# A graph layer with the node features stationary and 512 adjacency columns moving

## The chip, the cores and the metric

The kernel runs on one core of a Trainium2 chip. Its time is the device time of one execution in microseconds; the lower the better. A time "before" or "after" is the median of several executions. TensorE does matrix products, with a 128x128 stationary operand loaded first and a moving operand of up to 512 columns streamed through it; VectorE (DVE), ScalarE (ACT) and GpSimd (POOL) work on tiles of 128 partitions; SyncE (SP) issues most DMA transfers here. All engines run their own instruction lists and wait for one another by semaphores.

## The reference

A block of a graph network and a mixture of experts, in float32, on 4096 nodes with 256 channels:

```python
z = layernorm(x)                            # 4096 x 256
A = adj + eye(4096)                         # 4096 x 4096, not symmetric
d = rsqrt(sum(A, axis=1))                   # degrees: sums of the rows of A
A_hat = A * d[:, None] * d[None, :]
x = x + elu((A_hat @ z) @ w)                # w 256 x 256
y = layernorm(x)
logits = y @ gate_w + gate_b                # 8 experts, the best 2 of each row, softmax over these
x = x + sum over the 2 of weight * (relu(y @ w1[e] + b1[e]) @ w2[e] + b2[e])    # 256 -> 512 -> 256
```

The host only lays arrays out: `adj_in` holds 512x512 blocks of the transpose of adj, each contiguous as [128 partitions, 4, 512]; `adj_rows_in` is adj as it is.

## The kernel before, in words

The program is four pieces in a row: `graph_layer` (lines 131 to 882), `route` (the best two experts of each row, and where each row goes), `experts` (71 slots of 128 rows) and `combine`. The change is in `graph_layer` and in how two weight tensors are allocated around it.

Float32 accuracy is had from TensorE's float32r by splitting each operand into a rounded high part (ScalarE copies it to float32r) and the rest, the low part (VectorE subtracts). A product is then three matmuls: high by high, high by low, low by high. For the adjacency the two parts are made at L398 (ScalarE, 2048 elements per partition) and L586 (VectorE).

Before: x is normalised (VectorE, L533), transposed on TensorE (L769) and multiplied by w first (L781, sixteen batches of two tiles), which gives y = z w in 32 tiles. Then the product A y is taken. Its blocks are 512x512: a 128x128 piece of the transposed adjacency is stationary and one 128x256 tile of y moves (L802), 48 matmuls per block. A group of four blocks fills two strips of PSUM (four row tiles each), and VectorE adds each strip to `acc` (L581). The columns' factor d is folded into y (L419, L616), the rows' factor is applied at the end.

The order follows from the degrees. Rows come in four pairs of blocks, step t is pair t. `plan` (L46) makes for each step the blocks whose column sums are taken from the transposed adjacency that is multiplied anyway (kind BOTH: VectorE at L559 and GpSimd at L341 each fold half of a block into strips, and eight matmuls by ones, L814, sum over partitions), and the blocks whose rows must be summed ahead from the natural layout (kind DEG, 40 loads of 1 MB, 4 KB per row piece; ScalarE sums them by accumulation, L408, GpSimd halves some of them first, L327). The first step takes all 16 of its loads before any product. `raw` is a ring of four 1 MB slots; SP issues the loads in one list and waits before each until the slot's old block is used (L290 to L295). The split blocks `ar`, `al` are two deep.

In the last step every finished pair of row blocks gets the elu (exp at L431, GpSimd's max and add at L365 and L369, VectorE's min-add at L643), statistics, normalised rows (L661), transposes (L823) and logits (L833), between the products of the next pair; the last pair's comes as a tail. There the first six of sixteen expert weight matrices are also loaded and split (ScalarE L913, GpSimd L918); the others in `route`. ScalarE's square roots and exps need different tables, loaded at each change.

Of the kernel before, what the change touches and what calls it, by code (L numbers as in the profile page):

```python
# [14 lines left out]
P = 128  # L15
# [9 lines left out]
RING = 4  # L25
EARLY = 6
SUM_LAG = 3
# [13 lines left out]


DEG, BOTH, PROD = "deg", "both", "prod"


def plan():  # L46

    deg = [[(DEG, jp, t, s) for jp in range(t, NPAIR) for s in range(4)] for t in range(NPAIR)] + [[]]
    steps = []
    left = deg[0]
    for t in range(NPAIR):
        both = [(BOTH, jp, t, s) for jp in range(t) for s in range(4)]
        if t < 2:
            before = spread(both, left[:4]) + left[4:] if t else left
        else:
            before = spread(both[:-4], left) + both[-4:]  # L60
        ahead = deg[t + 1]
        now = (4, len(ahead) // 2, len(ahead), 0)[t]
        after = spread([(PROD, t, ip, s) for ip in range(t + 1) for s in range(4)], ahead[:now])
        left = ahead[now:]
        steps.append((before, after))
    return steps


def spread(pieces, others):

    out, k = [], 0
    for n, piece in enumerate(pieces):
        out.append(piece)
        while k < len(others) and (k + 1) * len(pieces) <= (n + 1) * len(others):
            out.append(others[k])
            k += 1
    return out
# [22 lines left out]
class Block:  # L100


    def __init__(self, n, kind, t, jp, ip, s, n_deg, n_both, n_prod):
        self.n, self.kind, self.t, self.jp, self.ip, self.s = n, kind, t, jp, ip, s
        self.j, self.strip, self.i = 2 * jp + s % 2, s // 2, 2 * ip + s // 2
        self.slot, self.load = n % RING, n // RING + 1
        self.multiplies = kind != DEG
        self.n_deg, self.n_both, self.n_prod = n_deg, n_both, n_prod

        self.halved = kind == DEG and ip == 0 and (jp, s) != (NPAIR - 1, 3)  # L110


def blocks_of(steps):

    out, n, n_deg, n_both, n_prod = [], 0, 0, 0, 0
    for t, parts in enumerate(steps):
        both = []
        for part in parts:
            row = []
            for kind, jp, ip, s in part:  # L120
                row.append(Block(n, kind, t, jp, ip, s, n_deg, n_both, n_prod))
                n += 1
                n_deg += kind == DEG
                n_both += kind == BOTH
                n_prod += kind != DEG
            both.append(row)
        out.append(both)
    return out


def graph_layer(nc, ctx, x, adj, adj_rows, w, gate_w, gate_b, const, rows, consts, at_const, acc, lg,
# [3 lines left out]


    steps = blocks_of(plan())
    every = [b for step in steps for part in step for b in part]
    at = {b.n: b for b in every}
    last_t = NPAIR - 1  # L140
# [7 lines left out]
    def sem(name):  # L148
        return ctx.enter_context(nc.semaphore(name))

    w1r, w1l, w2l = weights.w1r, weights.w1l, weights.w2l

    zr = w1r.rearrange("p e k f -> p (e k f)").rearrange("p (t c) -> p t c", c=C)
    zl = w1l.rearrange("p e k f -> p (e k f)").rearrange("p (t c) -> p t c", c=C)
    z = sb("z", [P, PT, C])
    raw = sb("raw", [P, RING, SUB, BW])

    parts_a = w2l.rearrange("p e k c -> p (e k c)").rearrange("p (h n a i) -> p h n a i", h=2, n=2, a=SUB)
    ar, al = parts_a[:, 0], parts_a[:, 1]

    sum_a = sb("sum_a", [P, NT, NPAIR])

    sum_v = sb("sum_v", [P, 2, 2, BW])
    sum_p = sb("sum_p", [P, 2, 2, BW])
# [3 lines left out]
    xtr = sb("xtr", [P, 2, YT * C], F32R)  # L168
    xtl = sb("xtl", [P, 2, YT * C], F32R)
    ones = sb("ones", [P, 1])  # L170
    stats = sb("stats", [P, PT, 6])
    mv = sb("mv", [P, NT, 2])
    rs = sb("rs", [P, 3, PT])
    rstd = sb("rstd", [P, NT])
    dinv = sb("dinv", [P, NT])
    gw = sb("gw", [P, KC, E])
    gb = sb("gb", [P, 1, E])

    flat = "p t c -> p (t c)"
    xe = [z[:, YT * k:YT * (k + 1), :].rearrange(flat) for k in range(2)]  # L180
    ee = [z[:, YT * (k + 2):YT * (k + 3), :].rearrange(flat) for k in range(2)]
    ee_end = ee + xe
    tail_slot = every[-4].slot
    x_end = raw[:, tail_slot, :, :]

    early = [raw[:, (tail_slot + 1 + n // 2) % RING, 2 * (n % 2):2 * (n % 2) + 2, :].rearrange("p a i -> p (a i)")
             for n in range(EARLY)]
    xh = [sum_v[:, k // 2, k % 2, :] for k in range(4)]
    xht = [sum_p[:, k // 2, k % 2, :] for k in range(4)]

    ps_prod = ps("ps_prod", [P, 2, SUB, C])
    ps_x = ps("ps_x", [P, 2, BW])
    ps_y = ps("ps_y", [P, 2, BW])
    ps_gate = ps_y[:, 0, 0:NT * E].rearrange("p (t e) -> p t e", e=E)
# [5 lines left out]
    x_loaded = [sem(f"x_loaded{i}") for i in range(NPAIR)]  # L200
    raw_loaded = [sem(f"raw_loaded{i}") for i in range(RING)]
    ones_set = sem("ones_set")
# [3 lines left out]
    var_inv = sem("var_inv")  # L206
    rstd_ready = sem("rstd_ready")
    var_root = sem("var_root")
    xn_ready = sem("xn_ready")
    xt_made = sem("xt_made")  # L210
    xt_high = sem("xt_high")
    xt_low = sem("xt_low")
    y_made = sem("y_made")
    y_high = sem("y_high")
    y_low = sem("y_low")
    summed_a = sem("summed_a")
    halved = sem("halved")
    summed_v = sem("summed_v")
    summed_p = sem("summed_p")
    folded_p = sem("folded_p")  # L220
    folded = sem("folded")
    deg_made = sem("deg_made")
    deg_inv = sem("deg_inv")
    deg_root = sem("deg_root")
# [3 lines left out]
    z_added = sem("z_added")  # L228
    a_high = sem("a_high")
    a_low = sem("a_low")  # L230
    block_done = sem("block_done")
    acc_added = sem("acc_added")
    xe_loaded = [sem(f"xe_loaded{i}") for i in range(2)]
    e_ready = sem("e_ready")
    relu_made = sem("relu_made")
    relu_added = sem("relu_added")
    x2_ready = sem("x2_ready")
    var2_inv = sem("var2_inv")
    var2_root = sem("var2_root")
    xh_ready = sem("xh_ready")  # L240
    xh_turned = sem("xh_turned")
    xht_ready = sem("xht_ready")
    logits_made = sem("logits_made")
    relu_end_made = sem("relu_end_made")
    relu_end_added = sem("relu_end_added")
    x_end_loaded = sem("x_end_loaded")
    rows_stored = [sem(f"rows_stored{i}") for i in range(4)]
    lg_ready = sem("lg_ready")

    x_pair = x.rearrange("(b t p) c -> b p t c", t=PT, p=P)  # L250
    x_v = x.rearrange("(b t p) c -> b p t c", t=YT, p=P)
    rows_v = rows.rearrange("(b t p) c -> b p t c", t=YT, p=P)
    BP = PT // YT


    adj_rows_v = adj_rows.rearrange("(b r p) (jp j) -> b jp p r j", r=2, p=P, jp=NPAIR)

    def rows_added(b):

        return [p.n_prod for p in every if p.kind == PROD and p.t == last_t][0] // 2 + b * YT // SUB + 1  # L260

    def n_both(t):

# [1227 lines left out]
```

## Time and profile before

| | |
|---|---|
| time, median of 3 | 938.73 us (934.12, 938.73, 938.75) |
| span of the profiled execution | 929.2 us, 15648 instructions |
| that execution's own time | not told apart among the three; they lie 4.9 to 9.6 us above the span |
| busy TensorE, weight loads | 726.0, 678.7 us (78%, 73%) |
| busy VectorE, ScalarE, GpSimd | 640.7, 367.9, 370.4 us (69%, 40%, 40%) |
| DMA | 165.59 MB, mean 178 GB/s |
| granted TensorE clock, mean | 0.900 |

How to read it: the span runs from the first to the last instruction of one execution. A busy share is an average over stages with different limits, so the stages are looked at one by one (rows below). Matmuls are pipelined: the time from one start to the next, not the duration of one, says how fast TensorE goes. The granted clock is 1.0 at 2.4 GHz and 0.5 at 1.2 GHz. A DMA share is that of 16 DMA engines.

### The profile page before, as it was taken

How to read it: one execution, taken by the hardware profiler on the slowest of the kernel's cores; microseconds unless marked ns; L12 is line 12 of the kernel's file. 1: busy time of each engine (PE TensorE's matmuls, PEld its weight loads, DVE VectorE, ACT ScalarE, POOL GpSimd, SP SyncE). 2: the span in 40 equal slices, each digit the busy share in tenths (PEclk: the TensorE clock that was granted, in tenths of full speed). 3: DMA queues.
4: the chain of work that ended last, by engine and by line, in shares of the span. 5: the costliest groups of instructions: out<-in, count | busy, mean ns of one | idle time of the engine just before them, and what ended most of it. 6: DMA issues, size and time to landing. Idle time of an engine off the chain costs nothing. (4 is left out here: it accounts for less than half of the span.)

```text
span 929.2 us, 15648 instructions
## 1 busy us (share of the span) xinstructions
PE 726.0 (78%) x5340; PEld 678.7 (73%) x5341; DVE 640.7 (69%) x931; ACT 367.9 (40%) x559; POOL 370.4 (40%) x260
## 2 busy tenths in 40 slices
PE   2664997998999999998999141269999999999900
PEld 2554997998999999998898141248878888888700
DVE  5997757589754899857676859945555555555546
ACT  2569676562454333443543522312222222222223
POOL 2471230037000455027764824535555555555400
PEclk9997997999999999998999555579999999999955
DMA  9679897785467554465552343222222222222169
GB/s 334 233 272 355 326 391 286 272 337 206 166 228 274 195 195 166 159 226 182 182 194 78 114 148 106 108 86 69 73 66 73 69 72 69 68 69 71 58 214 340
DMA packets 58048, 165.59 MB, mean 178 GB/s; under 512 B 5968, under 2 KB 31824, under 8 KB 49552
## 3 DMA queue, kind: packets, MB, share of 16 engines
q1 hardware_dynamic: 45872, 138.98, 41.3%
q0 software_dynamic: 7776, 21.77, 7.5%
q10 hardware_dynamic: 4352, 4.20, 1.3%
q8 instruction: 30, 0.49, 0.2%
q14 instruction: 18, 0.15, 0.0%
HBM read 147.23 MB, written 17.69 MB: 177 GB/s over the span
## 5 line engine op out<-in xcount | busy, mean ns | idle before, releaser
L802 PE MATMUL ps_prod<-w1r,w2l 128*128 128x256 f32 (+1 forms) x2048 | 378.9, 287 | 33.4 <-DVE w1l L616 19.3
L802 PEld LDWEIGHTS ps_prod<-w1r,w2l 128*128 128x128 f32 x2048 | 325.6, 195 | 35.7 <-issue 17.3
L802 PE MATMUL ps_prod<-w1l,w2l 128*128 128x256 f32 (+1 forms) x1024 | 292.6, 286 | 0.0
L586 DVE TENSOR_TENSOR w2l<-raw,w2l 128x2048 fp32r<-128x2048 f32 x64 | 155.3, 2429 | 80.4 <-ACT w2l L398 79.5
L802 PEld LDWEIGHTS ps_prod<-w1l,w2l 128*128 128x128 f32 x1024 | 199.7, 195 | 0.0
L398 ACT ACTIVATE w2l<-raw 128x2048 fp32r<-128x2048 f32 x64 | 122.4, 1913 | 167.0 <-PE ps_prod L802 167.0
L1249 POOL DMA_INDIRECT parts<-yo,dst x71 | 70.1, 987 | 116.2 <-DVE yo L1306 115.8
L1276 ACT ACTIVATE hr<-ps_ht 128x512 fp32r<-128x512 f32 x71 | 42.4, 597 | 117.6 <-PE ps_ht L1363 117.6
L1355 PE MATMUL ps_o<-w2r,hr 128*128 x284 | 85.5, 301 | 4.1 <-issue 2.5
L1241 POOL DMA_INDIRECT xg<-rows,ids x71 | 69.0, 972 | 33.3 <-PE ps_xt L1343 15.8
L1355 PE MATMUL ps_o<-w2l,hr 128*128 x284 | 80.3, 283 | 0.0
L1355 PE MATMUL ps_o<-w2r,hl 128*128 x284 | 80.2, 283 | 0.0
L341 POOL TENSOR_TENSOR sum_p<-sum_p,raw 128x1024 f32<-128x1024 f32 x18 | 57.6, 3201 | 49.5 <-DMA raw<-adj_in 49.1
L1306 DVE TENSOR_TENSOR yo<-ps_o,b2a 128x256 f32<-128x256 f32 x71 | 30.2, 425 | 64.6 <-PE ps_o L1355 64.6
L339 POOL COPY sum_p<-raw 128x1024 f32<-128x1024 f32 x6 | 8.3, 1391 | 165.1 <-DMA raw<-adj_in 165.1
L408 ACT ACTIVATE raw<-raw 128x1024 f32<-128x1024 f32 (+1 forms) x80 | 70.6, 887 | 2.2 <-DMA raw<-adj_rows_in 2.0
L1311 DVE SCALAR_TENSOR_TENSOR hl<-ps_ht,hr 128x512 fp32r<-128x512 f32 x71 | 49.1, 692 | 32.2 <-ACT hr L1276 32.2
L1332 PE MATMUL ps_h<-w1r,xgr 128*128 x142 | 62.3, 439 | 2.1 <-DVE xgl L1295 1.0
L1271 ACT ACTIVATE xgr<-ps_xt 128x256 fp32r<-128x256 f32 x71 | 27.3, 384 | 92.4 <-PE ps_xt L1343 92.4
L1355 PEld LDWEIGHTS ps_o<-w2r,hr 128*128 128x128 f32 x284 | 53.7, 189 | 11.1 <-issue 7.0
L1291 DVE TENSOR_TENSOR h<-ps_h,b1a 128x512 f32<-128x512 f32 x71 | 49.1, 692 | 17.7 <-PE ps_h L1332 16.9
L1332 PE MATMUL ps_h<-w1r,xgl 128*128 x142 | 56.6, 399 | 0.0
(151 smaller groups left out, 1243.9 us busy)
## 6 DMA issues: line engine op xcount, KB each, us to landing
raw<-adj_in SPq DMA_DIRECT2D x64, 1024.0 KB, 4.9
raw<-adj_rows_in SPq DMA_DIRECT2D x40, 1024.0 KB, 6.8
y<-parts SPq DMA_DIRECT2D x32, 256.0 KB, 8.8
b1a<-w_in SPq DMA_DIRECT2D x10, 512.0 KB, 3.5
acc<-x_in SPq DMA_DIRECT2D x4, 1024.0 KB, 11.5
rows<-sum_v SPq DMA_DIRECT2D x16, 256.0 KB, 2.4
out<-acc ACTq DMA_DIRECT2D x16, 256.0 KB, 5.8
z<-x_in POOLq DMA_DIRECT2D x12, 256.0 KB, 3.2
```

The lines of the kernel that those rows point to most:

```text
L341: pool.tensor_tensor(out, out, src, ALU.add).then_inc(summed_p, 1)
L398: act.activation(ar[:, b.n_prod % 2, :, :], raw[:, b.slot, :, :], ACT.Copy).then_inc(a_high, 1)
L408: last = act.activation(half, half, ACT.Copy, accum_out=sum_a[:, tile, b.jp:b.jp + 1])
L586: dve.tensor_tensor(al[:, k, :, :], raw[:, b.slot, :, :], ar[:, k, :, :].bitcast(F32), ALU.subtract).then_inc(a_low, 1)
L802: last = pe.matmul(ps_prod[:, strip, i, :], lhs, rhs, start=(half == 0 and i % 2 == 0 and sub == 0 and q == 0), stop=(half == 1 and sub == ...
L1241: pool.indirect_dma_start(xg[:, q % RG, :], None, rows, bass.IndirectOffsetOnAxis(ap=ids[:, q:q + 1].bitcast(U32), axis=0)).then_inc(xg_lo ...
L1249: pool.indirect_dma_start(parts, bass.IndirectOffsetOnAxis(ap=dst[:, q:q + 1].bitcast(U32), axis=0), yo[:, q % 2, :], None).then_inc(yo_st ...
L1276: act.activation(hr[:, k, :], ps_ht[:, k, :], ACT.Relu).then_inc(h_high, 1)
L1291: dve.tensor_tensor(h[:, :], ps_h[:, k, :], b1a[:, bass.ds(e, 1), :].rearrange("p e f -> p (e f)"), ALU.add).then_inc(h_ready, 1)
L1311: dve.scalar_tensor_tensor(hl[:, k, :], ps_ht[:, k, :], 0.0, hr[:, k, :].bitcast(F32), ALU.max, ALU.subtract).then_inc(h_low, 1)
L1332: last = pe.matmul(ps_h[:, k, :], lhs, rhs, start=(c == 0 and n == 0), stop=(c == KC - 1 and n == 2))
L1355: last = pe.matmul(ps_o[:, 1 - k, 0:C], lhs, rhs, start=(c == 0 and n == 0), stop=(c == KF - 1 and n == 2))
```

## The change

The order of the two matrix products is turned: M = A z is taken first, then M w. In the first product a 128x128 piece of z (normalised x times d) is stationary and 512 adjacency columns move, so a block is 24 matmuls of 512 columns instead of 48 of 256, and M comes out transposed (channels by nodes), which is the layout that the product by w needs as its stationary side. x is no longer transposed. After the last block of a row, M is split and multiplied by w in 24 matmuls of 256 columns, and relu and exp read the result from PSUM.

All degrees now come from natural rows: 64 units of 1 MB (128 rows by 2048 columns, 8 KB each), summed by ScalarE alone. GpSimd and VectorE fold nothing, and there are no matmuls by ones. The identity is added to the diagonal blocks by GpSimd. The first 8 units and x's first pair come before product 0; the other 56 are spread over the first 48 products (columns j = 0 to 5, all eight row blocks each). The last 16 products go by row block, two each (j = 6, 7), so that a row block is finished every two products. Inverse square roots are made on VectorE from an integer start and three Newton steps, so that ScalarE needs no square root. Normalising x is moved to GpSimd, normalising the new rows to ScalarE. The ring has five slots, split blocks are three deep, eight weight matrices are loaded early instead of six. x is read twice, as before.

Core of the diff (the new plan, the order on each engine, the product):

```diff
-RING = 4
-EARLY = 6
+RING = 5
+EARLY = 8
+HB = 3
+LAST = (NB - 2, NB - 1)
+LEAD = NB * (NB - len(LAST))
...
+    pairs = [(j, i) for j in range(LAST[0]) for i in range(NB)] + [(j, i) for i in range(NB) for j in LAST]
+    units = [(t, u) for t in range(NB) for u in range(2 * SUB)]
...
+    for _ in range(2 * SUB):
+        degree_unit(0)
+        n_deg += 1
+    ahead = len(units) - n_deg
+    for n_prod, (j, i) in enumerate(pairs):
+        items.append(Item(len(items), PROD, n_deg, n_prod, j=j, i=i))
+        while n_deg < len(units) and (n_deg - 2 * SUB) * (LEAD - 2) < (n_prod + 1) * ahead:
+            degree_unit(n_prod + 1)
+            n_deg += 1
...
+    z_due = {z_after[t] + 1: t for t in range(1, NB)}
+    chain_due = {z_after[t]: t for t in range(1, NB)}
+    norm_due = {z_after[2 * k - 1] + 5: k for k in range(1, NPAIR)}
+    x_due = {z_after[2 * k - 1] + 4: k for k in range(1, NPAIR)}
...
     @block.sync
...
+            if b.kind == PROD and b.n_prod in x_due:
+                k = x_due[b.n_prod]
+                sp.wait_ge(z_low, 2 * k)
+                load_pair(k)
...
     @block.gpsimd
...
+        normalise(0)
+        for b in items:
+            if b.diagonal:
+                add_diagonal(b)
+            if b.kind == PROD and b.n_prod - 2 in norm_due:
+                normalise(norm_due[b.n_prod - 2])
+            if b.n_prod >= LEAD and b.last and b.i >= 2:
+                add_rows(b.i - 2)
...
     @block.scalar
+        def sum_rows(b):
+            whole = raw[:, b.slot, :, :].rearrange("p a i -> p (a i)")
+            act.wait_ge(raw_loaded[b.slot], 16 * b.load)
+            act.activation(whole, whole, ACT.Copy, accum_out=sum_a[:, b.tile, b.half:b.half + 1]
+                           ).then_inc(summed_a, 1)
...
+        for b in items:
+            if b.kind == DEG:
+                sum_rows(b)
+                if b.n == 2 * SUB - 1:
+                    z_high_part(0)
+                continue
+            if b.n_prod >= LEAD + 2:
+                break
+            if HB <= b.n_prod < NB + HB:
+                first_copy(b.n_prod - HB)
+            a_high_part(b)
+            if b.n_prod in z_due:
+                z_high_part(z_due[b.n_prod])
...
     @block.vector
...
+        for b in products[:LEAD + 2]:
+            n = b.n_prod
+            a_low_part(b)
+            if NB <= n - 2:
+                add_block(n - 2)
+            if n in z_due:
+                z_low_part(z_due[n])
+            if n in chain_due:
+                degrees(chain_due[n])
+            if n in norm_due:
+                prepare(norm_due[n])
...
+        for i in range(NB):
+            ahead = final_products(i + 1)
+            if i:
+                whole_sum(i - 1)
+            if ahead:
+                a_low_part(ahead[0])
+            if i:
+                m_low_part(i - 1)
+            if i >= 2:
+                deviations2(i - 2)
+            if ahead:
+                a_low_part(ahead[1])
+            if i:
+                x2(i - 1)
...
     @block.tensor
+        def product(b):
+            if b.i == 0:
+                pe.wait_ge(z_low, b.j + 1)
+            pe.wait_ge(a_high, b.n_prod + 1)
...
+            for a in range(SUB):
+                for c in range(KC):
+                    out, at = ps_prod[:, b.group % 2, c, :], slice(c * P, (c + 1) * P)
+                    pe.matmul(out, zh[:, a, at], hi[:, a, :], start=b.first and a == 0, stop=False,
+                              skip_group_check=True)
+                    pe.matmul(out, zl[:, a, at], hi[:, a, :], start=False, stop=False, skip_group_check=True)
+            pe.wait_ge(a_low, b.n_prod + 1)
+            for a in range(SUB):
+                for c in range(KC):
+                    last = pe.matmul(ps_prod[:, b.group % 2, c, :], zh[:, a, c * P:(c + 1) * P], lo[:, a, :],
+                                     start=False, stop=b.last and a == SUB - 1, skip_group_check=True)
+            last.then_inc(block_done, 1)
...
+        for i in range(NB):
+            first, second = final_products(i)
+            product(first)
+            if i >= 3:
+                turn_rows(i - 3, 1)
+                row_logits(i - 3, 0)
+            if i:
+                times_w(i - 1)
+            if i >= 3:
+                row_logits(i - 3, 1)
+            product(second)
+            if i >= 2:
+                turn_rows(i - 2, 0)
```

`z_high_part(t)` on ScalarE waits for the degrees' chain of block t and for GpSimd's normalising of its pair; `first_copy` (ScalarE) takes the first product of each row block out of PSUM, `add_block` (VectorE) adds the others. `w2r` and `w2l` are both allocated after the graph layer.

## Rows read from the trace of the kernel before

**Rows 1.** Five stretches: length; PE, PEld, DVE, ACT, POOL busy us; PEclk, DMA share, GB/s

```profile
0.00:87.70 87.70, 40.77 (x256) 35.04 (x257) 71.24 (x168) 47.81 (x114) 36.02 (x20) 0.92 0.84 295
87.70:506.50 418.80, 394.83 (x3220) 392.33 (x3221) 309.76 (x314) 202.25 (x227) 145.59 (x75) 0.97 0.62 227
506.50:548.20 41.70, 17.16 (x94) 16.03 (x92) 26.23 (x45) 16.31 (x25) 20.67 (x11) 0.56 0.35 119
548.20:607.90 59.70, 11.10 (x68) 7.92 (x68) 55.48 (x75) 17.35 (x20) 28.97 (x13) 0.50 0.37 123
607.90:929.20 321.30, 262.15 (x1704) 227.40 (x1704) 178.05 (x332) 84.21 (x174) 139.10 (x142) 0.92 0.31 101
```

**Rows 2.** Waits (us in total, times, longest): the whole span, then 120 to 200 us

```profile
ACT w2l L398 <- PE ps_prod L802: 167.0, 51, 9.9
...
PE ps_prod L802 <- DVE w1l L616: 8.6, 1, 8.6
```

**Rows 3.** Timeline of TensorE at 160 us (start, us): one round of three matmuls

```profile
159.79 0.28 PE L802 MATMUL ps_prod<-w1l,w2l 128*128 128x256 f32 x1
160.15 0.28 PE L802 MATMUL ps_prod<-w1l,w2l 128*128 128x256 f32 x1
```

**Rows 4.** Timeline of TensorE, 512-column matmuls, at the lower and the full clock

```profile
613.17 0.63 PE L1332 MATMUL ps_h<-w1l,xgr 128*128 x1
613.60 0.63 PE L1332 MATMUL ps_h<-w1r,xgl 128*128 x1
...
701.39 0.39 PE L1332 MATMUL ps_h<-w1r,xgl 128*128 x1
701.62 0.40 PE L1332 MATMUL ps_h<-w1r,xgr 128*128 x1
```

**Rows 5.** Two stretches of busy DMA, columns as in rows 1

```profile
0.00:25.00 25.00, 6.96 (x36) 6.39 (x37) 14.98 (x49) 5.19 (x7) 7.37 (x8) 1.00 0.97 339
100.00:150.00 50.00, 41.45 (x335) 41.36 (x334) 35.99 (x34) 37.70 (x56) 14.18 (x5) 0.90 0.93 358
```

**Rows 6.** One line's instructions: ns min/median/max, first and last start, shapes

```profile
L398 ACT ACTIVATE w2l<-raw x64: 1892/1917/1921, 81.9 to 491.6; 128x2048 fp32r<-128x2048 f32 x64
...
L408 ACT ACTIVATE raw<-raw x80: 617/1041/1060, 26.7 to 308.6; 128x1024 f32<-128x1024 f32 x50, 128x512 f32<-128x512 f32 x30
...
L408 ACT ACTIVATION_READ_ACCUMULATOR raw<-raw x80: 182/187/208, 27.2 to 309.6; 128x1 f32 x80
...
L586 DVE TENSOR_TENSOR w2l<-raw,w2l x64: 2241/2292/4484, 83.8 to 493.5; 128x2048 fp32r<-128x2048 f32 x64
...
L419 ACT ACTIVATE w1r<-z,dinv x32: 492/494/508, 83.7 to 387.4; 128x256 fp32r<-128x256 f32 x32
...
L581 DVE TENSOR_TENSOR acc<-ps_prod,acc x26: 1210/1217/1220, 105.3 to 506.5; 128x1024 f32<-128x1024 f32 x26
```

**Rows 7.** Timeline of VectorE: statistics of eight tiles, two chained small operations

```profile
8.53 2.70 DVE L515 BATCH_NORM_STATS2 stats<-acc 128x6 f32<-128x256 f32 x8
...
140.11 0.17 DVE L504 TENSOR_TENSOR rs<-rs 128x8 f32<-128x8 f32 x1 [0.27 <-ACT rs L413]
140.32 0.17 DVE L505 TENSOR_TENSOR rs<-rs 128x8 f32<-128x8 f32 x1
```

**Rows 8.** GpSimd's instructions of two lines, columns as in rows 6

```profile
L365 POOL TENSOR_SCALAR acc<-acc,dinv x24: 1129/1214/3695, 414.1 to 494.1; 128x256 f32<-128x256 f32 x24
...
L918 POOL TENSOR_TENSOR w2l<-b1a,w2r x8: 2345/2840/3323, 558.9 to 594.0; 128x1024 fp32r<-128x1024 f32 x8
```

**Rows 9.** Timeline of TensorE at 506 us: transposed rows and logits

```profile
506.08 1.03 PE L823 MATMUL ps_x<-consts,sum_v 128*128 128x128 f32 x8
507.36 1.95 PE L833 MATMUL ps_y<-gw,sum_p 128*128 128x8 f32 x16 [0.25 <-ACT sum_p L444]
```

**Rows 10.** GpSimd's low parts in the tail (timeline), one VectorE line of routing (as rows 6)

```profile
520.38 15.19 POOL L918 TENSOR_TENSOR w1l<-raw,w1r 128x1024 fp32r<-128x1024 f32 x6
...
L1099 DVE TENSOR_TENSOR hot_r<-lane_b,pos_b x8: 1210/1214/3374, 570.8 to 600.9; 128x1024 bf16<-128x1024 bf16 x8
```

More of the change, by code:

```diff
@@ L40 @@
 WIDTHS = dict(ident=P, before=P, lane=P, tile=SLOTS, expert=E, step=NT, column=CW, row=1)
-DEG, BOTH, PROD = "deg", "both", "prod"
-def plan():
[L52 to L66, printed above, removed]
@@ L69, in spread, with __init__ @@
[L69 to L77, printed above, removed]
+RING = 5
[3 more added lines that the diff above has]
+LEAD = NB * (NB - len(LAST))
+ZS = 4
+PB = SUB * C
+MAGIC = float(0x5F3759DF)
+DEG, PROD = "deg", "prod"
+class Item:
+    def __init__(self, n, kind, n_deg, n_prod, t=0, unit=0, j=0, i=0):
+        self.n, self.kind, self.n_deg, self.n_prod = n, kind, n_deg, n_prod
+        self.slot, self.load = n % RING, n // RING + 1
+        self.t, self.tile, self.half = t, t * SUB + unit // 2, unit % 2
+        self.j, self.i = j, i
+        self.diagonal = kind == PROD and j == i
+        self.group = n_prod if n_prod < LEAD else LEAD + (n_prod - LEAD) // len(LAST)
+        self.first = n_prod < LEAD or j == LAST[0]
+        self.last = n_prod < LEAD or j == LAST[-1]
@@ L97, in step @@
         self.eng.wait_ge(self.sem, self.n)
[L100 to L128, printed above, removed]
 def graph_layer(nc, ctx, x, adj, adj_rows, w, gate_w, gate_b, const, rows, consts, at_const, acc, lg,
                 weights):
[L137 to L140, printed above, removed]
+    items, z_after = plan()
+    products = [b for b in items if b.kind == PROD]
+    z_due = {z_after[t] + 1: t for t in range(1, NB)}
+    chain_due = {z_after[t]: t for t in range(1, NB)}
+    norm_due = {z_after[2 * k - 1] + 5: k for k in range(1, NPAIR)}
+    x_due = {z_after[2 * k - 1] + 4: k for k in range(1, NPAIR)}
     def sb(name, shape, dt=F32):
@@ L521, in variances, with statistics @@
+        def statistics(tiles):
+            for k, tile in enumerate(tiles):
+                last = dve.bn_stats(stats[:, k, :], tile)
             step(last)
-            step(dve.tensor_scalar(rs[:, 2, :], mv[:, t * PT:(t + 1) * PT, 1], EPS, None, ALU.add))
-            dve.reciprocal(rs[:, 0, :], rs[:, 2, :]).then_inc(inv, 1)
-        def deviations(t, root):
-            dve.wait_ge(root, t + 1)
-            newton(rstd[:, t * PT:(t + 1) * PT], rs[:, 2, :], rs[:, 1, :], rs[:, 0, :], rstd_ready)
@@ new lines, in statistics, with deviations, prepare @@
+            step(last)
+        def deviations(where, width):
+            step(dve.tensor_scalar(rs[:, 0, 0:width], mv[:, 0:width, 1], EPS, None, ALU.add))
+            step(inverse_root(rstd[:, where[0], where[1]], rs[:, 0, 0:width], width))
+            return dve.scalar_tensor_tensor(nmr[:, where[0], where[1]], mv[:, 0:width, 0], -1.0,
+                                            rstd[:, where[0], where[1]], ALU.mult, ALU.mult)
+        def prepare(k):
+            dve.wait_ge(x_loaded[k], 16)
+            statistics([xs[:, t, :] for t in range(PT)])
+            deviations((0, slice(0, PT)), PT).then_inc(nmr_ready, 1)
```

883 lines of the change are left out of this document (312 added, 571 removed).

## The prediction

> **What bounds the kernel now.** I read the stretches first, then the instruction times, then the waits. The program is a row of stages that hardly overlap [rows 1]: an opening to 87.7 us in which TensorE is busy less than half of the time, 418.8 us of adjacency products, a tail of 41.7 us to the start of routing, routing 59.7, experts and combine 321.3. The change touches the first three; the last two have to be done in either kernel. In the product stage TensorE is the bound: 394.8 of 418.8 us busy, while the DMA engines run at a share of 0.62, and ScalarE's largest wait is for TensorE to free a split block [rows 2]. A product of one 512x512 block is 48 matmuls of 256 columns; three of them take 0.36 us [rows 3], so a block is 5.76 us at the full clock, 64 blocks 369, and the stage adds 50 us of waits and half clock (6.54 us per block). In the opening DMA is busy 0.84 of the time: 40 loads for the degrees' natural rows run beside x's transposes and x@w, and the first product waits for all 16 loads of its first step and for the eight tiles of x@w before it.
>
> **The change part by part.**
>
> *The matmuls.* A block becomes 24 matmuls of 512 columns. The expert stage has that width (w1 moves, 512 columns): 0.23 us from one start to the next [rows 4]. So 24 x 0.233 = 5.6 us a block, 64 blocks 358: only 11 us less than now. The wide moving operand alone is worth about 1%; what matters is what else moves.
>
> *The opening.* Transposes of x and x@w leave it. Product 0 now needs x's first pair and degrees of 512 rows: x (1 MB) and 8 natural loads of 1 MB. First bytes at about 2 us. The first 25 us move 339 GB/s at a share of 0.97, that is 350 when busy, 3.0 us for an x load [rows 5]. For 8 KB rows I take the stretch 100 to 150: 358 GB/s at 0.93, 385 when busy, 2.72 us a unit; by the wall 2.93 [rows 5]. The ring has five slots in place of four, so I take 2.8. Then 2 + 3 + 8 x 2.8 + 0.8 (constants) = 28.2. ScalarE's last sum: 2048 elements with a sum are not shown; the bounds are 1.92 (a copy of 2048) and 2.46 (two of 1024 at 1.04, each with a readout of 0.19), and I take 2.1, near the copy [rows 6]. Twelve chained small VectorE operations at 0.2 [rows 7] are 2.4 (the integer ones among them are not shown; I take them like the others, at most twice that), z's high parts 4 x 0.49, its low parts about as long: product 0 starts at about 37, not at 87.7. GpSimd's normalising of x (8 x 1.21 [rows 8]) starts at about 12 and is hidden by the loads.
>
> *The lead (48 products, 56 more natural loads).* Natural loads rise from 40 to 64, so 128 units of 1 MB are moved in place of 104. Up to the last unit of the lead that is 2 + 112 x 2.8 + 4 x loads of 3.0 + 1.6 for the small ones = 330 us. TensorE wants 37 + 48 x 5.6 = 306 and 2 for a cold start. ScalarE has 48 x 1.92 + 56 x 2.1 + 28 x 0.49 + 8 copies of about 1.05 = 232, VectorE 48 x 2.29 + 40 x 1.22 + 28 x about 0.5 + 35 of small chains and statistics = 207 [rows 6, 7]: both hidden. So DMA takes TensorE's place as the bound, 2.17 units a product, 6.0 us. The page on DMA of the Trainium skill (DMA: Bandwidth & Descriptors, section Specifications) puts HBM's limit for a core at about 358 GB/s; the trace's stretch has just that by the wall but more when busy, and by the rule the lead would be 14 us longer, 912 in all.
>
> Waits that the lead adds: SP stands before x loads 1 to 3 until z of the tile pair before is split, and all later blocks stand behind it; the load order puts that some two products late, so I cost it at nothing (at most 2 us each). ScalarE's z for blocks 2, 4, 6 waits for GpSimd's normalising, begun some 6 us after the statistics' turn and 10 to 14 us long; the plan's due times leave three products between for blocks 2 and 4 but two for block 6, so ScalarE, with the splits and sums behind it, stands there for 2 (low part) + 6 (statistics) + 12 (normalising) - 2 products of 6.0 = 8 us, of which split blocks in hand cover 2: I add 6 (between nothing, if TensorE has three blocks in hand, and 10). The diagonal, now added by GpSimd (four 128x128 pieces, between 0 and 4 x 1.13, by the 256-wide row [rows 8]), delays 6 splits; the ring covers it. From the last lead unit, product 47 needs split 1.92, low part 2.29, the PSUM sum queued behind it 1.22, its matmuls 5.6: 11. It ends at 330 + 6 + 11 = 347.
>
> *The last 16 products.* DMA has 16 units and x again, well below TensorE. For each of eight row blocks TensorE has two products 11.2, times w 24 x 0.12 = 2.9, turned rows 8 x 0.13 and logits 16 x 0.12 [rows 9]: 17.1. The other engines' chain of one block (sum 1.2, split on ScalarE 1.1, low part 1.2, times w, relu and exp 8 x 0.49, GpSimd's add 2.3 to 2.8 [rows 8], min-add 1.2, eight small steps of statistics) ends 18.4 us after the block's last product, one block later: 1.3 us late at VectorE, before a low part that waits for ScalarE till later anyway, so TensorE keeps 17.1. With the first block's missing parts: 11.2 + 7 x 17.1 - 6 = 125, so the last product ends at 472, where it is 506.5 now.
>
> *The tail.* The same kind of chain: sum, split, times w, relu and exp, x2, 13 chained operations, rows, logits. Square roots, and the table loads around them, go. Eight early weights instead of six: GpSimd's low parts, 6 in 15.19 us now [rows 10], become 8 x 2.56 = 20.5, and they start only when ScalarE's copies for them begin, behind elu and turned rows, about 17 us after the last product. The stage ends with the last of them, 17 + 20.5 + 1 = 39 (now 41.7). The logits themselves should be there at 32 to 35; if small VectorE operations stand behind GpSimd's as they do now, at 40 to 45. Routing starts at 511, 37 us before 548.2.
>
> *Routing.* Two weight pieces fewer are split beside its VectorE chain; one operation of that chain takes 3.37 us at most, beside GpSimd, and 1.21 at least [rows 10], so 2 x 2.15 = 4 us less.
>
> Sum: 929.2 - 37 - 4 = 888 of span. The three times (934.12 to 938.75) lie 4.9 to 9.6 above the profiled span, and the median 9.5; with that the forecast is 897 against 938.73, 4.4% faster. Its own range is 880 to 915.
>
> **The rivals.**
>
> B, TensorE stays the bound: units flow as fast as TensorE takes them. For it: the full-busy rate already gives 2.72, and five slots with 8 KB rows may give more. Against it: no stretch of 50 us has held it. Then the lead ends at 308 + 6, 33 us sooner: 864.
>
> C, the ring doesn't keep DMA full: units at 2.93, as by the wall now [rows 5], 15 us; the last blocks' chain shows through at 19 us each in place of 17.1, 13 us; GpSimd's low parts slow the tail's chained VectorE operations, 4 us. 929. For it: the stage before loses 50 us to such waits with more slack in DMA. Against it: split blocks are three deep now, not two, and no stage waits for all its degrees at once.
>
> D, slower: TensorE, no longer the bound, waits a little in every product, its clock falls to 1.2 GHz and it becomes the bound again. At the lower clock a 512-column matmul takes 0.43 [rows 4], a product 10.3, the lead 37 + 48 x 10.3 = 531 in place of 347: 1081. It decides from about 10 of the 48 products on (41.7 us of gain over 10.3 - 6.0). For it: the trace has the clock at 0.90 in the stretch with one wait of 8.6 us for z [rows 2, 5]. Against it: in the opening TensorE is busy 40.8 of 87.7 us and the granted clock is still 0.92 [rows 1], and the lead's gaps are about 0.4 us each. The Trainium skill (TensorE: Matmul & The Clock Gate, section HAM oscillation) tells of kernels whose short bursts between transfers fall back to the low clock at each wait, which would be this case; by the opening's clock the trace doesn't agree.
>
> E, the new layout buys nothing on TensorE: if 512 columns cost twice 256, a product is 5.76. The lead hides that and the last 16 products lose 2.6: 900, inside the forecast's range.
>
> **How the numbers follow.** A (with E) 0.50, B 0.20, C 0.21, D 0.06, another mishap that costs more than is won 0.03. The predicted time is A's. The range takes in B (864, less 4 for a shorter tail) and C (929, and 6 for its waits): 860 to 935; D and half of the edges are left out. Within 0.5%, about what a measurement can tell from no change, means 934 to 943.4. Faster by more: A, B and all but 0.03 of C, 0.88; same 0.03; slower 0.09.
>
> **What would show it.** First product at 35 to 40 us; from 45 to 330 us a DMA share of 0.93 or more with TensorE's clock near 1.0 and gaps below 1 us in each product (B: DMA share below 0.9 and no gaps; D: clock 0.5); one wait of ScalarE for GpSimd's third normalising; 512-column matmuls 0.23 apart; last product at 460 to 485; 16 to 18 us for each of the last row blocks; routing starting at 500 to 520 and lasting 54 to 57. The prediction is wrong if the lead ends outside 310 to 365, or if the tail is longer than now.

## Result, and the profile after

The kernel after the change takes 913.26 us (median of four runs, 910.33 to 915.11), the kernel before 937.16 in the same comparison (934.12 to 938.75). The ratio is 0.9735, 95% interval 0.9706 to 0.9763: 2.6% faster. The forecast was 897; the measured time lies inside its range and inside the likeliest case's own range, but the gain is 24 us where 42 were forecast.

These are the stretches of the kernel after, which answer to [rows 1] (length; busy time of PE, PEld, DVE, ACT, POOL; granted clock, DMA share, GB/s). They end at product 0's start, at the ends of products 47 and 63, at routing's start and at its end.

```profile
0.00:36.20 36.20, 0.00 (x0) 0.01 (x1) 10.18 (x47) 20.91 (x23) 6.19 (x16) 1.00 0.96 387
36.20:331.30 295.10, 273.93 (x1153) 220.27 (x1154) 203.07 (x289) 221.47 (x198) 32.76 (x44) 0.98 0.96 386
331.30:489.80 158.50, 133.10 (x675) 116.12 (x674) 82.92 (x165) 72.22 (x111) 22.76 (x15) 0.89 0.32 119
489.80:535.60 45.80, 16.90 (x96) 15.13 (x94) 27.43 (x45) 19.16 (x31) 20.90 (x10) 0.62 0.32 115
535.60:593.00 57.40, 11.10 (x68) 7.91 (x68) 51.26 (x75) 14.17 (x17) 24.20 (x13) 0.50 0.32 110
593.00:913.30 320.30, 261.95 (x1704) 227.54 (x1704) 177.85 (x332) 84.19 (x174) 137.59 (x141) 0.92 0.32 101
```

The reader should hold the five lengths against the forecast's sum. Opening and lead end at 331.3 (forecast 347, 15.7 early); the last 16 products take 158.5 (125, 33.5 late); the tail 45.8 (39, 6.8 late); routing 57.4 (55.7); experts and combine 320.3 (321.3). The errors sum to 25, which is 913.3 less 888.

The lead is bound as was forecast: DMA share 0.96 with TensorE's clock at 0.98, and only two stretches of 6 to 7 us at the lower clock (from about 95 and 272 us, each from within a gap of TensorE, of 4.75 and 3.54 us). The last 16 products are not: TensorE is busy 133 of 158 us, the DMA engines only 0.32, and the granted clock is 0.89. Who makes it wait? Here is SyncE's issue list in the kernel after, one period of that stage with the other engines beside it (timeline: start, us, engine, line, what; in brackets the idle time before it and what ended it):

```profile
397.16 2.40 POOL L302 TENSOR_TENSOR acc<-r,xs 128x1024 f32<-128x1024 f32 x1 [21.04 <-ACT r L364]
...
399.58 0.38 SPq L250 DMA_DIRECT2D xs<-x_in  x1
...
400.01 0.51 SPq L254 DMA_DIRECT2D rows<-xh  x1
400.56 2.03 SPq L243 DMA_DIRECT2D raw<-adj_in  x2
...
402.77 1.22 DVE L509 TENSOR_TENSOR acc<-ps_prod,acc 128x1024 f32<-128x1024 f32 x1
...
408.14 1.91 ACT L334 ACTIVATE w1l<-raw 128x2048 fp32r<-128x2048 f32 x1 [5.28 <-DMA raw<-adj_in]
409.96 1.04 ACT L356 ACTIVATE mh<-acc 128x1024 fp32r<-128x1024 f32 x1
...
412.29 1.22 DVE L514 TENSOR_TENSOR ml<-acc,mh 128x1024 fp32r<-128x1024 f32 x1
...
413.57 0.58 PE L613 MATMUL ps_out<-wr,mh 128*128 128x256 f32 x1 [4.64 <-DVE ml L514]
...
419.10 1.57 ACT L364 ACTIVATE r<-ps_out,dinv 128x256 f32<-128x256 f32 x4 [1.01 <-PE ps_out L613]
...
420.81 2.40 POOL L302 TENSOR_TENSOR acc<-r,xs 128x1024 f32<-128x1024 f32 x1 [21.25 <-ACT r L364]
```

It is a closed loop. GpSimd's x + relu ends at 399.56. Only then may SyncE reload x for a later row block into the buffer that is now free (L250, at 399.58). The adjacency loads (L243) stand behind that in the same list and start at 400.56, although DMA is two thirds idle. ScalarE gets them at 408.14. Its split of the finished sum (L356) stands behind the block's split in ScalarE's list; the sum itself was there at 403.99 (L509). Then come the low part, w's matmuls at the lower clock, relu at 419.10, and GpSimd's next add at 420.81: a period of 23.7 us, of which 2.4 are the add, 8.6 the loads, 5.4 the splits, 5.5 w, 1.7 relu. The forecast had 17.1. Of SyncE's waits before the expert stage this one is the largest (us over the whole span, times, longest):

```profile
SPq L250 <- POOL acc L302: 130.1, 6, 27.9
```

The stores of finished rows (L254) stand in the same place of the list, but their three waits (42.8 us) all fall after the last adjacency load, so they hold none back. TensorE loses time in two ways here. It stands idle five times, for 4.5 to 5.5 us, and w's matmuls after each gap run at the lower clock, as the same period in three stretches shows (columns as above):

```profile
396.00:408.90 12.90, 12.90 (x66) 10.79 (x65) 4.24 (x10) 3.83 (x9) 2.40 (x1) 1.00 0.63 237
408.90:413.60 4.70, 0.06 (x2) 0.03 (x1) 3.51 (x3) 4.50 (x4) 0.00 (x0) 0.85 0.06 24
413.60:419.70 6.10, 6.10 (x32) 6.10 (x32) 4.16 (x13) 2.68 (x6) 0.00 (x0) 0.55 0.00 0
```

### The profile page after: what moved, and what is told of

Read it like the earlier page. It is cut to its first block and busy times, and to the rows that moved or that the text cites. A ratio compares the mean times of both kernels' runs of the same rounds, so it can differ in the third digit from the quotient of the medians.

```text
span 913.3 us, 12197 instructions
## 1 busy us (share of the span) xinstructions
PE 697.0 (76%) x3692; PEld 587.0 (64%) x3693; DVE 552.7 (61%) x950; ACT 432.1 (47%) x553; POOL 244.4 (27%) x237
## 5 line engine op out<-in xcount | busy, mean ns | idle before, releaser
L593 PE MATMUL ps_prod<-w1l,w1r 128*128 128x512 f32 x344 | 138.7, 403 | 50.2 <-ACT w1l L334 36.2
L492 DVE TENSOR_TENSOR w1l<-raw,w1l 128x2048 fp32r<-128x2048 f32 x43 | 99.1, 2304 | 81.4 <-ACT w1l L334 81.3
L324 ACT ACTIVATE raw<-raw 128x2048 f32<-128x2048 f32 x64 | 122.3, 1912 | 36.5 <-DMA raw<-adj_rows_in 36.4
L595 PE MATMUL ps_prod<-w1l,w1r 128*128 128x512 f32 x344 | 136.6, 397 | 0.0
L593 PEld LDWEIGHTS ps_prod<-w1l,w1r 128*128 128x128 f32 x344 | 66.3, 193 | 68.0 <-issue 54.3
L334 ACT ACTIVATE w1l<-raw 128x2048 fp32r<-128x2048 f32 x43 | 82.2, 1910 | 51.6 <-DMA raw<-adj_in 21.9
L599 PE MATMUL ps_prod<-w1l,w1r 128*128 128x512 f32 x344 | 85.0, 389 | 0.0
L595 PEld LDWEIGHTS ps_prod<-w1l,w1r 128*128 128x128 f32 x344 | 66.3, 193 | 13.5
L593 PE MATMUL ps_prod<-third,w1r 128*128 128x512 f32 x168 | 68.1, 405 | 7.2 <-DVE acc L502 6.2
L599 PEld LDWEIGHTS ps_prod<-w1l,w1r 128*128 128x128 f32 x344 | 64.6, 188 | 13.4
L492 DVE TENSOR_TENSOR third<-raw,third 128x2048 fp32r<-128x2048 f32 x21 | 48.1, 2290 | 40.3 <-ACT third L334 40.3
L289 POOL TENSOR_TENSOR raw<-raw,consts 128x128 f32<-128x128 f32 x32 | 17.5, 576 | 194.9 <-DMA raw<-adj_in 194.9
L595 PE MATMUL ps_prod<-third,w1r 128*128 128x512 f32 x168 | 67.1, 399 | 0.0
```

What stands on the lines that cost most here:

```text
L324: act.activation(whole, whole, ACT.Copy, accum_out=sum_a[:, b.tile, b.half:b.half + 1]).then_inc(summed_a, 1)
L334: act.activation(a_hi[b.n_prod % HB], raw[:, b.slot, :, :], ACT.Copy).then_inc(a_high, 1)
L492: dve.tensor_tensor(a_lo[b.n_prod % HB], raw[:, b.slot, :, :], a_hi[b.n_prod % HB].bitcast(F32), ALU.subtract).then_inc(a_low, 1)
L593: pe.matmul(out, zh[:, a, at], hi[:, a, :], start=b.first and a == 0, stop=False, skip_group_check=True)
L595: pe.matmul(out, zl[:, a, at], hi[:, a, :], start=False, stop=False, skip_group_check=True)
L599: last = pe.matmul(ps_prod[:, b.group % 2, c, :], zh[:, a, c * P:(c + 1) * P], lo[:, a, :], start=False, stop=b.last and a == SUB - 1, ski ...
```

## Experiments

All times are medians, ratios to the kernel before in the same comparison. Experiments 3 and 5 to 10 are built on others, as each says.

**1. The row reloads behind the adjacency loads**: each reload stands one row block later in SyncE's list, each store two. Theory S: the loop above. Rivals: C (the row block's own chain, behind the splits on ScalarE) and H (the lower clock).

```diff
             if b.n_prod >= LEAD and b.last:
-                load_again(b.i)
-                if b.i >= 3:
-                    store_rows(b.i - 3)
-        store_rows(NB - 3)
+                if b.i:
+                    load_again(b.i - 1)
+                if b.i >= 5:
+                    store_rows(b.i - 5)
+        store_rows(NB - 5)
+        load_again(NB - 1)
+        store_rows(NB - 4)
+        store_rows(NB - 3)
```

> SyncE's list alone is changed: in the last 16 products the reload of x for a row block and the store of finished rows stand one and two row blocks later in it, behind the adjacency loads. Theory S (the adjacency loads of the next row block come late, because they stand behind a reload that waits for GpSimd's add of the row block two before): the distance of two row blocks falls from 24 us to 17 to 18, the last product ends at about 447 in place of 490, time about 872. Theory C (the row block's own chain, sum, split, times w, relu, exp, min-add, behind the splits of the next blocks on ScalarE, is 24 us long whatever the loads do): the distance stays at 22 to 24, time 905 to 915. Theory H (the half clock, 6.8 us in every row block, stretches it): the distance stays, since the gaps that lower the clock stay.

878.03 us (876.25 to 880.53), ratio 0.9387 [0.9347, 0.9426]: 35 us less than the change as made. Stretches as above, of this kernel: lead, last 16 products, tail.

```profile
36.00:328.00 292.00, 273.04 (x1153) 220.31 (x1154) 203.43 (x289) 221.18 (x198) 33.24 (x44) 0.98 0.98 394
328.00:451.60 123.60, 121.44 (x675) 104.72 (x674) 81.72 (x165) 72.23 (x111) 22.11 (x15) 1.00 0.38 142
451.60:498.80 47.20, 19.09 (x97) 17.17 (x94) 27.94 (x45) 19.16 (x31) 20.80 (x9) 0.58 0.32 112
```

The gain is in the middle row, 158.5 to 123.6 (forecast 125); the lead ends 3.3 us sooner, for which no run shows a cause, and the tail is 1.4 longer. Of the 34.9 us, 23.2 were TensorE's idle time and 11.7 the longer time of the same 675 matmuls; the clock stays at 1.00 there now: the low clock came with the gaps. Theory S holds and C falls; of H so much is left that the lower clock was a part of what the loop cost. The reload still waits for GpSimd (91.2 us in all), but the loads behind it are now those of a later row block, and no split waits for them. The period is 16.3 to 16.6 us, and TensorE itself fills it: its longest idle times in the stage are 1.44 and 0.63 us. Another chain runs close behind (timeline):

```profile
398.63 2.41 POOL L306 TENSOR_TENSOR acc<-r,xs 128x1024 f32<-128x1024 f32 x1 [13.93 <-ACT r L368]
...
401.14 1.39 DVE L524 SCALAR_TENSOR_TENSOR acc<-e,acc 128x1024 f32<-128x1024 f32 x1 [4.01 <-POOL acc L306]
...
404.43 1.22 DVE L513 TENSOR_TENSOR acc<-ps_prod,acc 128x1024 f32<-128x1024 f32 x1
405.68 1.06 ACT L360 ACTIVATE mh<-acc 128x1024 fp32r<-128x1024 f32 x1
...
407.90 1.22 DVE L518 TENSOR_TENSOR ml<-acc,mh 128x1024 fp32r<-128x1024 f32 x1
...
409.17 0.38 PE L617 MATMUL ps_out<-wr,mh 128*128 128x256 f32 x1
...
415.27 2.40 POOL L306 TENSOR_TENSOR acc<-r,xs 128x1024 f32<-128x1024 f32 x1 [11.57 <-ACT r L368]
```

VectorE's min-add of the block before (L524) waits for GpSimd, and the next block's sum (L513) stands behind it; its low part (L518) is there at 409.12, just when TensorE comes to w (L617). So little slack is left there.

**2. The finished sum before the next block's split** (on ScalarE, and the low parts on VectorE likewise), in the change as made.

```diff
+            if i:
+                m_high_part(i - 1)
             if ahead:
                 a_high_part(ahead[0])
-            if i:
-                m_high_part(i - 1)
```

> ScalarE's and VectorE's order alone is changed: in the last 16 products the finished sum of a row block is split before the next adjacency block, on both engines; SyncE's list is as in the changed kernel. Theory S: the late loads stay late relative to the relu, but the relu no longer waits for them, so it and the loads behind it come 5 to 7 us earlier in each round: distance 17 to 19, time 872 to 885. Theory C with ScalarE's order as its cause: distance 17 to 18, time about 872. If only the loads matter and the order doesn't: distance 22 to 24, time 905 or more.

905.48 us (901.61 to 905.67), ratio 0.9662 [0.9621, 0.9703], 8 us less. From the second row block to the seventh the first matmuls by w come 19 to 27 us apart, and SyncE's wait at L250 is still 120 us. Theory S had expected 872 to 885 of this edit and missed; the order on ScalarE and VectorE carries only a part of the loop.

**3. Both.**

> Both edits, the later reloads on SyncE and the finished sum first on ScalarE and VectorE. If the two waits are one ring (load late, so the split of the sum is late, so relu, so the reload, so the load), one cut is enough and both together give what the better one gives, within 4 us. If they are two separate delays, both together give the sum of the two gains. TensorE's own work per row block is 17.1 us by the prediction's terms, less 0.3 for the faster matmuls: not below 16.5.

887.3 us (884.29 to 891.91), ratio 0.9471 [0.9428, 0.9514]: 9 us more than with the first edit alone. Neither expectation came: the order of the splits doesn't add to the first edit, it takes away. The timeline shows where:

```profile
427.75 1.40 DVE L524 SCALAR_TENSOR_TENSOR acc<-e,acc 128x1024 f32<-128x1024 f32 x1 [3.99 <-POOL acc L306]
...
431.04 1.22 DVE L513 TENSOR_TENSOR acc<-ps_prod,acc 128x1024 f32<-128x1024 f32 x1
...
432.30 1.06 ACT L360 ACTIVATE mh<-acc 128x1024 fp32r<-128x1024 f32 x1 [5.23 <-DVE acc L513]
433.26 1.89 ACT L338 ACTIVATE third<-raw 128x2048 fp32r<-128x2048 f32 x1
```

ScalarE now stands idle 5.23 us for a sum that VectorE makes late, with the next block's split behind it in the list; in the first experiment that time went to the split. A row block takes 18.2 to 18.4 us, and TensorE stands up to 2.5 us before w for the low part that comes after that sum.

**4. Narrow moving operands:** each 512-column matmul of the change as made cut into two of 256, in the same order and with the same stationary pieces, each loaded once for either half. The third product (low by high) is cut likewise.

```diff
-                    pe.matmul(out, zh[:, a, at], hi[:, a, :], ...)
-                    pe.matmul(out, zl[:, a, at], hi[:, a, :], ...)
+                    for z_ in (zh, zl):
+                        for h in range(2):
+                            half = slice(h * C, (h + 1) * C)
+                            pe.matmul(out[:, half], z_[:, a, at], hi[:, a, half], ...)
```

> The changed kernel with every adjacency matmul cut into two of 256 columns (48 a block, z still stationary and loaded twice). A block takes 24 x 2 x 0.12 = 5.76 us in place of 5.44. Theory D (DMA bounds the lead, as predicted): the lead hides it, the time grows by at most 5 us. Theory P (TensorE bounds the lead): 48 x 0.32 = 15 us in the lead, and up to 5 in the last 16 products: 928 to 933.

916.37 us (915.39 to 918.29), ratio 0.9794 [0.9755, 0.9832]; only 3 us more, and the intervals overlap. TensorE's busy time in the lead rises from 273.9 to 284.6 us and weight loads from 220 to 283, and a block goes at 5.76 us from start to start instead of 5.44, but product 47 ends at 331.6 (331.3 without the cut): the loads set it.

```profile
36.00:331.60 295.60, 284.61 (x2306) 283.19 (x2307) 203.60 (x290) 221.74 (x199) 33.24 (x44) 0.98 0.96 387
```

**5. ScalarE's z(6) three products later**, on top of the first edit. The forecast's wait is there in the change as made: ScalarE stands from 270.1 to 277.1 us, in the row below 6.92 us for the degrees' chain (VectorE L450), whose small operations take up to 0.50 us each, in place of 0.16, beside GpSimd's normalising.

```profile
277.06 1.70 ACT L343 ACTIVATE w1r<-xs,dinv 128x256 fp32r<-128x256 f32 x4 [6.92 <-DVE dinv L450]
```

```diff
+    z_due = {n + (3 if t == 6 else 0): t for n, t in z_due.items()}
```

> Base: the kernel with SP's row reloads behind the adjacency loads (878 us). Edit: ScalarE's split of z(6) falls due three products later, so that it does not stand waiting for GpSimd's normalise of that pair. Theory Z (the wait is a stall of its own): the gap of TensorE at products 37 to 39 and its stretch at half clock go, 4 to 9 us less, 869 to 874 us. Rival M (the transfers of the lead bound it, and the wait is made up for by the ring afterwards): the first product of the last sixteen starts at the same 328 us, and the time is 876 to 880.

876.26 us (875.9 to 879.04), ratio 0.9381 [0.9344, 0.9418]: no change against 0.9387, and product 47 ends at 327.8 (328.0 without the edit). M holds: the wait goes, and nothing is won. TensorE's gaps there stay as well; they end with VectorE's PSUM sums (L507), which stand behind the statistics of the pair and the degrees' chain:

```profile
271.12 0.47 PE L598 MATMUL ps_prod<-third,w1r 128*128 128x512 f32 x1 [1.96 <-DVE acc L507]
...
278.55 0.47 PE L598 MATMUL ps_prod<-w1l,w1r 128*128 128x512 f32 x1 [1.71 <-DVE acc L507]
```

**6. GpSimd's low parts after the last deviations**, on top of the first edit. In the change as made the tail looks so (timeline of VectorE and GpSimd):

```profile
505.72 18.46 POOL L696 TENSOR_TENSOR w1l<-raw,w1r 128x1024 fp32r<-128x1024 f32 x8 [2.72 <-ACT w1r L691]
...
508.13 2.27 DVE L445 TENSOR_SCALAR rsi<-rs 128x4 int32<-128x4 int32 x1
...
521.94 2.26 DVE L449 SCALAR_TENSOR_TENSOR rs<-rs 128x4 f32<-128x4 f32 x1
524.23 0.16 DVE L450 SCALAR_TENSOR_TENSOR rs<-rs 128x4 f32<-128x4 f32 x1
```

While GpSimd subtracts (eight of 2.31 us), each VectorE operation on four elements takes 2.26 us, as long as one of GpSimd's; when these end at 524.2 the same operation takes 0.16. The page SBUF — State Buffer of the Trainium skill (section SBUF: two separate sides) says that VectorE and GpSimd share a port pair as an exclusive lock: whichever starts first of a GpSimd operation and a VectorE operation in a two-port mode or with two SBUF inputs holds it for the whole instruction. These rows agree, one VectorE operation let in for each of GpSimd's; which of the conditions the small operations meet, no run here shows.

```diff
         add_rows(NB - 1)
+        pool.wait_ge(nmr2_ready, NB)
         for n in range(EARLY):
             weights.low_part(pool, n, early[n])
```

> Base as in the run above. Edit: GpSimd begins the low parts of the projection weights only when VectorE has the last deviations (a wait on nmr2). Theory L (GpSimd's long subtractions hold back each small VectorE operation of that chain, 2.3 us each in place of 0.2): the tail from the last product to the logits falls from 47 to 38 to 41 us, 870 to 873 in all, if the routing does not then wait for the low parts (8 of 2.33 us, 19 us of work). Rival R: the low parts are wanted by then, and the 6 to 8 us come back as a later start of the expert products; 877 to 880.

870.2 us (868.81 to 872.34), ratio 0.9314 [0.9277, 0.9351], 7.8 us less than the first edit alone (the intervals just touch; the stages tell the two apart). L holds, and a part of what R named comes too. The logits come at 485.3 instead of 497.9, but the eight low parts now begin at 471.41 and end at 489.9, and routing begins at 490.2 (498.8 in the first experiment): of 12.6 us won at the logits, 8.6 are left there. A second cost is seen in ScalarE's row: its eight copies stand ahead of the last rows, whose deviations are ready at 471.3.

```profile
468.44 7.67 ACT L696 ACTIVATE w1r<-raw 128x1024 fp32r<-128x1024 f32 x8
476.01 2.06 ACT L385 ACTIVATE xh<-acc,nmr,rstd 128x256 f32<-128x256 f32 x4
```

**7. Half the bytes for the degrees**, on top of the first edit: of the natural units after the first ringful only half is loaded, so the degrees are not the reference's; every engine's work stays.

```diff
-                sp.dma_start(raw[:, b.slot, :, :]..., adj_rows_v[b.tile, b.half])
+                part = SUB if b.load == 1 else SUB // 2
+                sp.dma_start(raw[:, b.slot, 0:part, :]..., adj_rows_v[b.tile, b.half][:, 0:part * BW])
```

> Base as in the run above. Left out: of all natural rows but the first ringful only half is loaded (the sums over them run over as many elements as before, some of them old), so the degrees are not those of the reference; every operation of the engines stays. Theory D (transfers set the lead): the opening is 3 to 7 us shorter, the lead falls from 292 towards TensorE's 48 blocks of 5.44 us and its stalls, 270 to 278 us, and the time to 850 to 860. Rival E (engines set it: ScalarE's sums and splits, or TensorE itself): the lead stays within 5 us, 870 to 878.

854.43 us (853.35 to 854.86), ratio 0.9137 [0.9102, 0.9171], 24 us less. The lead of this kernel:

```profile
33.20:307.00 273.80, 266.66 (x1153) 218.07 (x1154) 204.07 (x289) 217.11 (x198) 37.20 (x44) 0.99 0.86 318
```

DMA's share falls to 0.86 and TensorE is busy 267 of 274 us: now TensorE is the bound. Full-size loads cost 18 us of lead and 3 of opening, 21 of the 24.

**8. Edits 1, 5 and 6 together.**

> The row reloads behind the adjacency loads, z(6) three products later, and the low parts behind the last deviations, together. If the three are independent the sum of the two runs above: 863 to 868 us by theories Z and L; 868 to 874 if only one of them holds; 876 to 880 if neither does.

868.58 us (865.69 to 872.72), ratio 0.9293 [0.9245, 0.9341]: the same as experiment 6 (0.9314, the intervals overlap), as follows from experiment 5.

**9. Sixteen natural units ahead of product 0**, on top of the first edit; the other 48 are spread over the lead.

```diff
+OPEN = 16
...
-    for _ in range(2 * SUB):
-        degree_unit(0)
+    for n in range(OPEN):
+        degree_unit(n // (2 * SUB))
...
-        while n_deg < len(units) and (n_deg - 2 * SUB) * (LEAD - 2) < (n_prod + 1) * ahead:
+        while n_deg < len(units) and (n_deg - OPEN) * (LEAD - 2) < (n_prod + 1) * ahead:
```

> Base: the kernel with SP's row reloads behind the adjacency loads (878 us). Edit: sixteen natural units stand ahead of product 0 in place of eight; the other 48 are spread over the lead. Product 0 should start at 57 to 60 us in place of 36. Theory D (the lead ends when its 112 MB are there, whatever the order): the wait is made up for in the lead, product 47 ends at 328 to 334 and the time is 878 to 884. Rival O (the opening is time by itself, and an earlier product 0 is what the change won): the lead keeps its 292 us, product 47 ends at 350, and the time is 898 to 902.

877.15 us (875.75 to 881.0), ratio 0.9379 [0.9344, 0.9414], as without it (0.9387). Opening and lead:

```profile
0.00:53.80 53.80, 0.04 (x1) 0.08 (x2) 9.34 (x47) 36.45 (x39) 6.19 (x16) 1.00 0.97 399
53.80:328.60 274.80, 265.83 (x1153) 218.54 (x1154) 204.34 (x289) 205.45 (x182) 36.35 (x44) 0.99 0.98 394
```

Product 0 starts 18 us later and product 47 ends at 328.6 instead of 328.0. Here it doesn't matter when the first product starts; it matters when the last of 112 MB arrives.

**10. Four weight matrices early instead of eight**, on top of edits 1 and 6.

```diff
-EARLY = 8
+EARLY = 4
```

> Base: the row reloads behind the adjacency loads and GpSimd's low parts behind the last deviations (870 us). Edit: four weight matrices are loaded and split in the graph layer in place of eight, the other four in routing. Theory R (the tail now ends with GpSimd's last low part, 4 us after the logits, and ScalarE's eight copies hold back the normalised rows): ScalarE's four copies and GpSimd's 4 x 2.33 end sooner, the logits come 3 to 4 us and routing begins 8 to 10 us earlier; routing with twelve low parts beside its VectorE chain gets 0 to 6 us longer: 861 to 868. Rival Q (routing ends with GpSimd's parts or ScalarE's, not with VectorE's chain): the four matrices cost there what they save here, 4 x 2.33 and more, 869 to 874.

869.37 us (867.95 to 870.33), ratio 0.9287 [0.9261, 0.9313]. The same tail and routing (to the first gather of rows for the experts) in experiment 6 (first fence) and here:

```profile
452.20:490.20 38.00, 18.22 (x96) 16.29 (x94) 11.02 (x44) 19.05 (x31) 20.83 (x9) 0.61 0.39 139
490.20:545.90 55.70, 11.09 (x68) 7.91 (x68) 51.36 (x75) 14.17 (x17) 22.77 (x12) 0.50 0.33 113
```

```profile
452.20:482.30 30.10, 18.03 (x94) 16.15 (x92) 10.86 (x44) 15.27 (x27) 11.60 (x5) 0.64 0.31 106
482.30:546.40 64.10, 11.09 (x68) 7.92 (x68) 59.80 (x75) 17.95 (x21) 35.06 (x15) 0.50 0.37 128
```

Q holds: routing starts 7.9 us sooner and is 8.4 longer; VectorE's same 75 operations take 59.8 us instead of 51.4 beside four low parts more, which take 12.3 there instead of 9.2 in the tail. Experiments 6, 8 and 10 are the fastest versions that do all of the work, 868.6 to 870.2 us, 7% below before; their intervals don't tell them apart.

## Why the prediction was right in sign, and 16 us too low

- **The bound of the lead: right.** DMA takes TensorE's place. Experiments 4 (TensorE's time up by 11 us, lead unchanged), 7 (fewer bytes, shorter lead) and 9 (later start, same end) show it from three sides. Rival B, 864, falls with the same runs. E's premise is wrong (a block takes 5.44 us with 512 columns and 5.76 with 256), but its result is nearly right for the whole: the width is worth about 3 us here, and the intervals overlap.
- **Its size: 15.7 us too long**, in two terms. A unit was taken at 2.8 us; 386 GB/s is 2.72 for 1.05 MB, and 112 x 0.08 is 9. And 6 us were added for the wait at z(6), which came at that place (the degrees' chain ended last, 1 us after GpSimd's normalising) but adds nothing on a path that the loads set (experiment 5). Without them the sum gives 347 - 15 = 332; measured 331.3. The sentence that took HBM's limit of 358 GB/s from the Trainium skill (DMA: Bandwidth & Descriptors, section Specifications) would have erred further: 386 GB/s were held for 295 us, and 394 in experiments 1 and 9.
- **The opening: right.** 36.2 us for 37. But experiment 9 shows that its length was never a term of its own.
- **The last 16 products: the step that failed.** "DMA has 16 units and x again, well below TensorE" is true of the bytes (share 0.32) and says nothing of when they are asked for. The step counted no wait for SyncE there, and "TensorE keeps 17.1" followed. The reload of x waits for GpSimd, and the adjacency loads stand behind it: 23.7 us a row block, 158.5 instead of 125. With the reloads one row block later in the list it is 123.6 and TensorE works without a long gap (experiment 1), so the terms of the step were right and the wait was the one left out. The forecast had looked at SyncE's waits for x in the lead, and not at the same list's end. Rival C named 19 us a block, but for the chain of engines alone; experiment 1 leaves that chain as it is and has 16.3 to 16.6.
- **The tail: 6.8 us too short.** The case that the text gave as an alternative ("if small VectorE operations stand behind GpSimd's") is what came: the logits' last operations end 45 us after the last product. Rival C had it too, at 4 us. Experiment 6 shows the cause, and also that GpSimd's own end, which the forecast put at 39 us, is the next bound (38.0).
- **Routing and the rest: right** within 2 us (57.4 and 320.3, forecast 55.7 and 321.3).
- **Rival D** (the low clock) doesn't decide: 0.98 in the lead. In the last 16 products the lower clock does come, with gaps of 4.5 to 5.5 us, and goes with them.
- **The 9.5 us between span and time: wrong.** In the runs of this study a run's time is 1.8 us above its own span. By that the profiled execution of before took 931.0 us, and the rest of the 4.9 to 9.6 us was its distance to three slower ones. Without that error the forecast would have been 890, and 23 us too low instead of 16: one wrong term hid a part of another.
- **The forecast's own signs.** It named itself wrong "if the tail is longer than now": the tail is, 45.8 against 41.7. The last product (489.8, not 460 to 485), the row blocks (23.7, not 16 to 18) and routing's start (535.6, not 500 to 520) miss as well. That the total is 16 us off and no more is in part luck: the lead's 15.7 us too many and the last term's 7.7 (9.5 for 1.8) stand against 40 too few in the last products and the tail.

By the profiled spans, before to after: products end at 489.8 instead of 506.5 (16.7 us), the tail is 4.1 longer, routing 2.3 and the rest 1.0 shorter. The missing gain is in the stretch of the last 16 products, where 35 us can be had back by moving a few lines in SyncE's list.

## What to carry to other kernels

A list of transfers on one engine is a queue with waits in it: for each transfer, write down what it waits for and what stands behind it, at the end of the stage too; a reload that waits for the end of a chain must not stand right ahead of loads that start the chain. Where transfers set the end of a stage, as in this lead, a wait of 7 us and a start 18 us later cost nothing (experiments 5 and 9), so the sum goes by bytes. And a chain of tiny VectorE operations beside long GpSimd operations should be priced by GpSimd's instruction: here 2.26 us each beside 2.31, not 0.16.

## What the runs showed that was not expected

- VectorE operations of 0.16 us take 2.26 each beside GpSimd's subtractions of 1024 elements (2.31 each in that tail). The same subtractions take 2.34 to 3.32 in routing, where VectorE's operations are larger.
- Stretches of 1 MB loads with 8 KB rows hold 386 to 399 GB/s for 50 to 295 us, at DMA shares of 0.96 to 0.98; before, the stretch of 50 us that was read had 358 at a share of 0.93 [rows 5].
- The granted clock fell in each of the five gaps of 4.5 to 5.5 us of the last 16 products (0.89 in the mean) and stood at its lower level for 6 to 7 us each time; in experiment 1, with no gap above 1.44 us there, it stayed at 1.00. The length of a gap alone doesn't decide: in the lead one of 3.53 us (change as made, from 185.0 us) left the clock at 1.00, one of 1.86 us (experiment 1, from 258.6 us) was followed by 0.50.
